# Moving the first layer's chunks and VectorE's two reads of x1 to other places in a four-slot group

## The chip, the cores and the metric

The kernel runs on one core of one Trainium2 chip. The metric is the device time of one launch in microseconds (us). TensorE (PE in the profile, with its weight loads as PEld) does the matmuls, VectorE is DVE, ScalarE is ACT, GpSimd is POOL, and SyncE (SP) issues most transfers.

## The reference

A batch of 1024 examples looks up 39 embeddings of 16 numbers each. Three layers of a compressed interaction network follow, each with 128 outputs, and then a small tower (400 to 512 to 256 to 1):

```python
x0 = e                                    # (1024, 39, 16)
for W in (f0, f1, f2):                    # xk starts as x0
    z = einsum('bfd,bgd->bfgd', x0, xk)   # all pairs of fields
    xk = einsum('bpd,pm->bmd', z, W)      # to 128 rows: x1, x2, x3
    # the sum of xk over d goes to the tower
h = relu(concat(sums, dense_ctx) @ W_top1 + b1)
y = relu(h @ W_top2 + b2) @ W_top3
```

## The kernel before, in words

The batch is cut into 8 tiles of 128 examples, a tile into 4 groups of 32 examples (512 columns of example and dimension), and a group into 4 slots of 128 columns. So there are 16 slots in a tile and 128 in all. Everything on TensorE, VectorE, ScalarE and GpSimd is issued in an order written out by hand: each engine has a function `body(t, first, left)` that walks over the 16 slots of a tile, and tables at the head of the file say behind which unit of which slot an extra piece of work stands. Engines meet only through semaphores. Each engine works through its own list in order, so an instruction that waits holds up everything behind it on that engine.

**The second layer** fills the slots. A slot has ten units (`unit`, L791 to L811), numbered 0 to 9; each handles four of the 39 fields (unit 9 three). A unit is three matmuls of x1's high and low parts with the high and low parts of the weights (L807, L808, L811), all into one of five PSUM banks, `ring`, at the unit's number modulo 5. Then the bank is read and multiplied by the first-layer inputs `x0r`: by VectorE for units 2, 5 and 8 (one instruction, L657), by ScalarE for units 0, 1, 3, 4, 6, 7, 9 (one instruction for each field, L516). TensorE may fill a bank again only when it was scaled: unit u of a slot waits for unit u - 5, and units 0 to 4 for units 5 to 9 of the slot before. So unit 3 of a slot waits for VectorE's scaling of unit 8 of the slot before, and unit 2 for ScalarE's scaling of unit 7. VectorE also sums each scaled slot in two halves (`sum_x2`, L674), one slot later, between its scalings: scaling of unit 2, first half, unit 5, second half, unit 8. ScalarE begins a slot only when the slot two before it is summed.

**The first layer** of the next group runs beside the second layer of this one. It has seven chunks (`first_layer`, L771 to L789), numbered 0 to 6, that add up in one bank, `x1_ps`. Even chunks are three matmuls with split operands (L786 to L788), odd ones one matmul in full fp32 (L779). `FIRST_LAYER_AT` says for each slot of a group behind which unit which chunk stands; `FIRST_LAYER_AT_FIRST` says it for the first group of the first tile. Chunk 0 waits until VectorE has read the bank's last content twice. When chunk 6 is done, ScalarE copies the bank to x1's high part (`high_x1`, L507, at `HIGH_X1_AT`), VectorE makes the low part from it (`low_x1`, L637, at `LOW_X1_AT`) and sums the bank for the tower (`sum_x1`, L644, at `SUM_X1_AT`). Such a place is a slot of the group and a unit (on ScalarE) or a step (on VectorE, where steps 0, 2 and 4 are the scalings of units 2, 5 and 8, and 1 and 3 the two half sums). The first unit of the next group needs both parts.

**Other work between the units:** one `gram` (two matmuls, L820) a slot, behind unit 3 in most slots; the transposes of the first-layer inputs behind unit 5 of a group's first slot (L766); and in every tile but the first the third layer of the tile before (L835), two matmuls behind each unit from unit 8 of slot 1 to unit 7 of slot 3. GpSimd makes the first layer's products and their split parts (L374, L385, L391) in the order of chunks, up to about two slots ahead, then `spread` (L403) for the gram, and issues the gathers. SP stores the gathered rows and reads them back shifted; the shift of a group waits until chunk 6 of the group two before is used (L311).

Behind the last slot come the tower's layers, the last gram and the last third layer. In the last group there is no first layer, and VectorE makes low parts of the tower's operands (L682) between its scalings; the first of GpSimd's copies for it (L422) waits for the last `sum_x1`.

Of the kernel before, what the change touches and what calls it, by code (L numbers as in the profile page):

```python
# [53 lines left out]
TAKES_IN_PHASE = ((0, 1, 2), (3, 4, 5), (6, 7), (8, 9))  # L54

PRODUCTS_IN_PHASE = ((0, 1), (2, 3), (4, 5), (6,))
FIRST_LAYER_AT_FIRST = {1: {4: 0, 7: 1}, 2: {0: 2, 2: 3, 4: 4, 6: 5, 8: 6}}
FIRST_LAYER_AT = ({1: 0, 4: 1, 7: 2}, {3: 3, 7: 4}, {2: 5, 5: 6}, {})
HIGH_X1_AT = (2, 9)
LOW_X1_AT = (3, 0)  # L60
SUM_X1_AT = (3, 2)
TURN_X0R_AT = {1: (0, 5), 2: (4, 5), 3: (8, 5), 0: (12, 5)}
COPY_X0R_AT = {1: (0, 6), 2: (4, 6), 3: (8, 6), 0: (12, 6)}

# [30 lines left out]
def cin_tower(nc, ids, bases, tables, ident, block_mask, w0a, w0b, w1, w2, dense_t, wt1, wt1d, bt1, wt2, bt2, wt3, out):  # L95
    with ExitStack() as ctx:
# [382 lines left out]
        def _(act):  # L479
# [8 lines left out]
            def copy_x0r(t, g):  # L488
                n = t * GROUPS + g
                act.wait_ge(x0r_turned, n + 1)  # L490
                if isinstance(n, int) and n < 2:
                    act.wait_ge(ones_set, 1)
                else:

                    act.wait_ge(vector_scaled, (n - 1) * SLOTS_G * NV)
                    act.wait_ge(spread_made, (n - 1) * SLOTS_G)
                nc.scalar.activation(x0r[:, g % 2, :, 0:FIELDS],
                                     misc_ps[:, 0:SLOTS_G * FIELDS].rearrange("p (j f) -> p j f", f=FIELDS),
                                     ACT.Copy).then_inc(x0r_copied, 1)

            def high_x1(t, g):
                n = t * GROUPS + g
                act.wait_ge(pairs_used, (n + 1) * CHUNKS)

                if not (isinstance(n, int) and n < 2):
                    act.wait_ge(unit_made, (n - 1) * SLOTS_G * UNITS)
                nc.scalar.activation(x1h[:, g % 2, :], x1_ps[:], ACT.Copy).then_inc(x1_high, 1)  # L507
# [32 lines left out]
            def body(t, first, left):  # L540
                for i in range(SLOTS):
# [6 lines left out]
                    for u in SCALAR_UNITS:  # L548
# [6 lines left out]
                        for gn in range(GROUPS):  # L555
# [3 lines left out]
                            if copy_x0r_at(gn, first) == (i, u):  # L559
                                copy_x0r(tn, gn)  # L560
                        if HIGH_X1_AT == (j, u) and (g + 1 < GROUPS or left):
                            high_x1(t + (g + 1) // GROUPS, (g + 1) % GROUPS)
# [43 lines left out]
        def _(dve):  # L606
# [25 lines left out]
            def low_x1(t, g):  # L632

                n = t * GROUPS + g
                dve.wait_ge(pairs_used, (n + 1) * CHUNKS)
                dve.wait_ge(x1_high, n + 1)
                nc.vector.tensor_tensor(x1l[:, g % 2, :], x1_ps[:], x1h[:, g % 2, :].bitcast(F32),  # L637
                                        ALU.subtract).then_inc(x1_low, 1)

            def sum_x1(t, g):  # L640

                n = t * GROUPS + g
                nb = GROUP_COLS // DIM
                nc.vector.tensor_reduce(S[:, 0, bass.ds(n * nb, nb)],  # L644
                                        x1_ps[:].rearrange("p (b d) -> p b d", d=DIM), AX.X, ALU.add
                                        ).then_inc(x1_low, 1)
# [49 lines left out]
            def body(t, first, left):  # L696
                for i in range(SLOTS):
# [5 lines left out]
                    for step in range(5):  # L703
# [6 lines left out]
                        if g + 1 < GROUPS or left:  # L710
                            if LOW_X1_AT == (j, step):
                                low_x1(t + (g + 1) // GROUPS, (g + 1) % GROUPS)
                            if SUM_X1_AT == (j, step):
                                sum_x1(t + (g + 1) // GROUPS, (g + 1) % GROUPS)
# [38 lines left out]
        def _(pe):  # L753
# [102 lines left out]
            def body(t, first, left):  # L856
                for i in range(SLOTS):
                    for u in range(UNITS):
# [12 lines left out]
                        g, j = divmod(i, SLOTS_G)  # L871
                        places = FIRST_LAYER_AT_FIRST.get(i, {}) if first and g == 0 else FIRST_LAYER_AT[j]
                        if u in places and (g + 1 < GROUPS or left):
# [128 lines left out]
```

## Time and profile before

| | us |
|---|---|
| median of 3 runs | 1314.53 (1313.37 to 1316.16) |
| the profiled execution | 1313.01 |
| span of its instructions | 1311.2 |
| PE busy | 1269.5 |
| VectorE busy | 1018.4 |
| ScalarE busy | 1011.6 |
| GpSimd busy | 920.8 |

A page of the profile gives busy times of one execution. Matmuls overlap in it and their ends are modelled, so TensorE's pace is read from the starts of its instructions. A view of waits adds up, for each instruction, the idle time before it and names what ended it; a timeline lists an engine's instructions in order of time.

### The profile page before, as it was taken

Reading aid. Unit: us, or ns where it says so; the run is one execution under the profiler, and the core shown is the slowest. Engines: PE = TensorE matmul, PEld = TensorE weight load, DVE = VectorE, ACT = ScalarE, POOL = GpSimd, SP = SyncE. Lnnn points to the kernel's source line nnn. Section 1 sums busy time; section 2 is a strip of 40 time slices with the busy share of each in tenths; the row PEclk is TensorE's granted clock in tenths of the full one; section 3 lists DMA queues with packets and bytes.
Section 4 is the critical chain, followed back from the end, with each engine's and each line's share of the span. In section 5 each row is a group of like instructions: output and inputs, shape, how many; then the busy total and the mean of one; then the engine's idle time right before and its main releaser. Section 6 shows DMA issues by size and latency. Waiting matters only on the chain. (4 is left out here: it accounts for less than half of the span.)

```text
span 1311.2 us, 21325 instructions
## 1 busy us (share of the span) xinstructions
PE 1269.5 (97%) x5748; PEld 998.1 (76%) x5748; DVE 1018.4 (78%) x769; ACT 1011.6 (77%) x3667; POOL 920.8 (70%) x962
## 2 busy tenths in 40 slices
PE   6889999999999999999999999999999999999988
PEld 6567777777787777877777777877778777877777
DVE  2568887788877887788877888788877888688991
ACT  1568887888868888688877888688887888778961
POOL 7688888588847887488875888488874888642200
PEclk9999999999999999999999999999999999999999
DMA  6515332123231222223221222212222232200100
GB/s 183 136 13 146 72 71 70 58 70 70 70 68 13 69 67 64 64 69 69 69 43 27 69 69 70 68 18 69 66 62 62 69 69 69 50 19 1 40 16 1
DMA packets 161932, 80.91 MB, mean 62 GB/s; under 512 B 139706, under 2 KB 146208, under 8 KB 161600
## 3 DMA queue, kind: packets, MB, share of 16 engines
q1 hardware_dynamic: 151460, 77.31, 22.5%
q0 software_dynamic: 10240, 2.58, 2.3%
q14 instruction: 57, 0.47, 0.1%
q8 instruction: 19, 0.31, 0.1%
q10 hardware_dynamic: 156, 0.24, 0.1%
HBM read 71.89 MB, written 8.20 MB: 61 GB/s over the span
## 5 line engine op out<-in xcount | busy, mean ns | idle before, releaser
L516 ACT ACTIVATE scaled<-ring,x0r 128x128 f32<-128x128 f32 x3456 | 959.7, 435 | 227.2 <-PE ring L811 213.2
L674 DVE TENSOR_REDUCE x<-scaled 128x64 f32<-128x2560 f32 x256 | 718.9, 2808 | 0.1
L807 PE MATMUL ring<-W1h,x1h 128*128 128x512 f32 (+1 forms) x1280 | 572.2, 447 | 18.2 <-DVE scaled L657 17.4
L811 PE MATMUL ring<-W1h,x1l 128*128 128x512 f32 (+1 forms) x1280 | 498.8, 390 | 0.0
L808 PE MATMUL ring<-W1l,x1h 128*128 128x512 f32 (+1 forms) x1280 | 498.2, 389 | 0.0
L657 DVE TENSOR_TENSOR scaled<-ring,x0r 128x512 f32<-128x512 f32 x384 | 262.1, 688 | 235.2 <-PE ring L811 231.1
L365 POOL DMA_INDIRECT emb<-in_tables,idx x320 | 310.3, 970 | 80.1 <-issue 76.2
L807 PEld LDWEIGHTS ring<-W1h,x1h 128*128 128x128 f32 x1280 | 241.2, 188 | 95.4 <-DVE scaled L657 29.6
L808 PEld LDWEIGHTS ring<-W1l,x1h 128*128 128x128 f32 x1280 | 241.9, 189 | 63.9 <-issue 20.9
L374 POOL TENSOR_TENSOR shifted<-shifted 117x512 f32<-117x512 f32 (+1 forms) x217 | 281.0, 1296 | 11.6 <-DMA shifted<-rows 10.3
L811 PEld LDWEIGHTS ring<-W1h,x1l 128*128 128x128 f32 x1280 | 240.6, 188 | 53.0 <-DVE x1l L637 0.4
L403 POOL TENSOR_TENSOR spread<-x0r,mask 128x320 f32<-128x320 f32 x128 | 95.1, 743 | 197.5 <-PE gram_ps L820 152.3
L391 POOL TENSOR_TENSOR pairs_l<-shifted,pairs_h 117x512 fp32r<-117x512 f32 x124 | 159.7, 1288 | 2.7
L779 PE MATMUL x_ps<-shifted,W 117*128 117x512 f32 (+1 forms) x200 | 103.1, 602 | 0.4 <-DVE shifted L629 0.4
L835 PEld LDWEIGHTS misc_ps<-gram,W 128*128 128x128 f32 x624 | 91.2, 190 | 14.4 <-issue 3.4
L820 PE MATMUL gram_ps<-spread,x 128*128 128x320 f32 x256 | 90.8, 436 | 6.3 <-POOL spread L403 4.8
L835 PE MATMUL misc_ps<-gram,W 128*128 128x128 f32 x624 | 92.3, 274 | 0.0
L385 POOL CAST pairs_h<-shifted 117x512 fp32r<-117x512 f32 x124 | 75.3, 607 | 0.3
L528 ACT ACTIVATE gram<-gram_ps 128x320 f32<-128x320 f32 x128 | 64.0, 500 | 8.0 <-PE gram_ps L820 8.0
L820 PEld LDWEIGHTS gram_ps<-spread,x 128*128 128x128 f32 x256 | 48.3, 190 | 18.8 <-issue 6.0
L779 PEld LDWEIGHTS x_ps<-shifted,W 117*128 117x128 f32 (+1 forms) x200 | 38.5, 193 | 15.4 <-issue 3.4
L786 PE MATMUL x_ps<-pairs_h,W0h 117*128 117x512 f32 x124 | 49.3, 397 | 0.6 <-POOL pairs_l L391 0.6
(75 smaller groups left out, 456.2 us busy)
## 6 DMA issues: line engine op xcount, KB each, us to landing
shifted<-rows SPq DMA_DIRECT2D x64, 468.0 KB
shifted<-rows SPq DMA_DIRECT2D x32, 702.0 KB
shifted<-rows SPq DMA_DIRECT2D x93, 78.0 KB
rows<-emb SPq DMA_DIRECT2D x96, 72.0 KB
emb<-in_tables,idx POOLq DMA_INDIRECT x320
W<-in_w SPq DMA_DIRECT2D x2, 2496.0 KB, 13.0
WT_raw<-in_wt SPq DMA_DIRECT2D x1, 768.0 KB, 4.3
rows<-emb SPq DMA_DIRECT2D x32, 18.0 KB
```

The costliest lines, as they stand in the source:

```text
L365: pool.indirect_dma_start(emb[0:lanes, g % 2, i, :], None, tables, bass.IndirectOffsetOnAxis(ap=idx[0:lanes, g, i:i + 1], axis=0)).then_in ...
L374: pool.tensor_tensor(shifted[0:height, g % 2, o + 1, :], shifted[0:height, g % 2, 0, :], shifted[0:height, g % 2, o + 1, :], ALU.mult).the ...
L391: pool.tensor_tensor(pairs_l[0:height, q, :], shifted[0:height, g % 2, o + 1, :], pairs_h[0:height, q, :].bitcast(F32), ALU.subtract).then ...
L516: last = nc.scalar.activation(scaled[:, i % 2, pair, :, j2], ring[u % RING][:, (f - a) * CROSS:(f - a + 1) * CROSS], ACT.Copy, scale=x0r[: ...
L657: nc.vector.tensor_tensor(scaled[:, i % 2, q:q + 2, :, :].rearrange("p q m j -> p q j m"), ring[u % RING][:].rearrange("p (q j m) -> p q j ...
L674: nc.vector.tensor_reduce(x2[:, i % X2_RING, cols], scaled[:, i % 2, :, cols, :].rearrange("p q m j -> p m q j"), AX.XY, ALU.add).then_inc ...
L779: mm = nc.tensor.matmul(x1_ps[:], W0[used, o, :], shifted[used, g % 2, o + 1, :], start=first, stop=last)
L807: nc.tensor.matmul(dst, x1h[:, g % 2, c], W1h[:, w], start=True, stop=False)
L808: nc.tensor.matmul(dst, x1h[:, g % 2, c], W1l[:, w], start=False, stop=False)
L811: nc.tensor.matmul(dst, x1l[:, g % 2, c], W1h[:, w], start=False, stop=True).then_inc(unit_made, 1)
L820: nc.tensor.matmul(gram_ps[:, 0:(FIELDS + 1) * SLOT_B], x2[:, i % X2_RING, :], spread[:, i % SPREAD_RING, :, :].rearrange("p f b -> p (f b)"),
L835: mm = nc.tensor.matmul(misc_ps[:, 0:TILE_B], W2[:, f, :], gram[:, f, :], start=(f == 0), stop=(f == FIELDS - 1))
```

## The change

The chunks of the first layer stand behind other units, in the same order; VectorE's low part goes from behind the scaling of unit 2 in a group's fourth slot to behind that of unit 8 in the third slot; its sum goes from behind the scaling of unit 5 to behind that of unit 8 in the fourth slot; ScalarE's high part goes from behind unit 9 to behind unit 6 of the third slot. Nothing is added or removed.

```diff
-FIRST_LAYER_AT_FIRST = {1: {4: 0, 7: 1}, 2: {0: 2, 2: 3, 4: 4, 6: 5, 8: 6}}
-FIRST_LAYER_AT = ({1: 0, 4: 1, 7: 2}, {3: 3, 7: 4}, {2: 5, 5: 6}, {})
-HIGH_X1_AT = (2, 9)
-LOW_X1_AT = (3, 0)
-SUM_X1_AT = (3, 2)
+FIRST_LAYER_AT_FIRST = {1: {4: 0, 6: 1, 8: 2}, 2: {0: 3, 1: 4, 2: 5, 4: 6}}
+FIRST_LAYER_AT = ({4: 0, 7: 1}, {1: 2, 4: 3, 7: 4}, {1: 5, 3: 6}, {})
+HIGH_X1_AT = (2, 6)
+LOW_X1_AT = (2, 4)
+SUM_X1_AT = (3, 4)
```

## Rows read from the trace of the kernel before

**Rows 1.** The page's first part: engine, busy us, share of the span, instructions.
```profile
PE 1269.5 (97%) x5748; PEld 998.1 (76%) x5748; DVE 1018.4 (78%) x769; ACT 1011.6 (77%) x3667; POOL 920.8 (70%) x962
```

**Rows 2.** Waits of the span: waiting, waited for, us in total, times, longest.
```profile
POOL spread L403 <- PE gram_ps L820: 152.3, 34, 18.0
...
PE ring L807 <- DVE scaled L657: 17.4, 27, 1.4
```

**Rows 3.** The same view of the last 111 us.
```profile
PE ring L807 <- DVE scaled L657: 3.8, 4, 1.4
```

**Rows 4.** Timeline, a group's first slot: start, us, engine, line, idle before.
```profile
618.89 0.39 PE L808 MATMUL ring<-W1l,x1h 128*128 128x512 f32 x1
...
619.13 0.40 PE L811 MATMUL ring<-W1h,x1l 128*128 128x512 f32 x1
...
619.35 1.28 DVE L657 TENSOR_TENSOR scaled<-ring,x0r 128x512 f32<-128x512 f32 x2
...
620.09 0.19 PEld L807 LDWEIGHTS ring<-W1h,x1h 128*128 128x128 f32 x1 [1.00 <-DVE scaled L657]
...
620.43 0.40 PE L808 MATMUL ring<-W1l,x1h 128*128 128x512 f32 x1
```

**Rows 5.** Timeline of VectorE, third and fourth slot of the group before it.
```profile
602.59 0.69 DVE L657 TENSOR_TENSOR scaled<-ring,x0r 128x512 f32<-128x512 f32 x1 [1.41 <-PE ring L811]
...
611.50 0.69 DVE L657 TENSOR_TENSOR scaled<-ring,x0r 128x512 f32<-128x512 f32 x1 [1.41 <-PE ring L811]
612.11 0.68 DVE L637 TENSOR_TENSOR x1l<-x_ps,x1h 128x512 fp32r<-128x512 f32 x1
612.71 2.81 DVE L674 TENSOR_REDUCE x<-scaled 128x64 f32<-128x2560 f32 x1
615.43 0.68 DVE L657 TENSOR_TENSOR scaled<-ring,x0r 128x512 f32<-128x512 f32 x1
616.03 0.68 DVE L644 TENSOR_REDUCE S<-x_ps 128x512 f32 x1
```

**Rows 6.** Timeline of PE, third slot: last matmuls of units 2 to 6.
```profile
602.16 0.39 PE L811 MATMUL ring<-W1h,x1l 128*128 128x512 f32 x1
...
603.71 0.40 PE L811 MATMUL ring<-W1h,x1l 128*128 128x512 f32 x1
...
604.94 0.40 PE L811 MATMUL ring<-W1h,x1l 128*128 128x512 f32 x1
...
605.64 0.39 PE L811 MATMUL ring<-W1h,x1l 128*128 128x512 f32 x1
...
607.04 0.40 PE L811 MATMUL ring<-W1h,x1l 128*128 128x512 f32 x1
```

**Rows 7.** Timeline, end of the third slot: ScalarE, and one weight load.
```profile
607.47 1.15 ACT L516 ACTIVATE scaled<-ring,x0r 128x128 f32<-128x128 f32 x4 [0.95 <-PE ring L811]
...
608.80 1.94 ACT L516 ACTIVATE scaled<-ring,x0r 128x128 f32<-128x128 f32 x7
...
610.37 0.19 PEld L807 LDWEIGHTS ring<-W1h,x1h 128*128 128x128 f32 x1
...
610.55 0.68 ACT L507 ACTIVATE x1h<-x_ps 128x512 fp32r<-128x512 f32 x1
```

**Rows 8.** First tile: stretch, its length, busy us by engine, granted PE clock.
```profile
68.00:70.00 2.00, 1.95 (x4) 1.50 (x5) 0.00 (x0) 0.00 (x0) 1.64 (x2) 0.50 0.08 8
70.00:72.00 2.00, 2.00 (x7) 1.52 (x7) 0.00 (x0) 1.15 (x4) 1.68 (x3) 0.66 0.06 4
```

**Rows 9.** Timeline, third slot of the first tile, around its longest wait.
```profile
62.69 2.51 POOL L374 TENSOR_TENSOR shifted<-shifted 117x512 f32<-117x512 f32 x2
...
62.88 0.40 PE L811 MATMUL ring<-W1h,x1l 128*128 128x512 f32 x1
...
68.05 1.40 PE L820 MATMUL gram_ps<-spread,x 128*128 128x320 f32 x2 [4.77 <-POOL spread L403]
```

**Rows 10.** Timeline of VectorE, last tile, unit 2 of its twelfth slot.
```profile
1222.57 0.69 DVE L657 TENSOR_TENSOR scaled<-ring,x0r 128x512 f32<-128x512 f32 x1 [1.48 <-PE ring L811]
```

## The prediction

> **What bounds the kernel now.** I began with the page's busy times: PE 97%, no other engine above 78% [rows 1]. So TensorE's list of work sets the pace, and what an edit can win is time in which that list stands still. The waits of PE come next: the largest line of the span is a unit's first matmul, held 27 times by a scaling on VectorE, 17.4 us [rows 2]; 4 of the 27, with 3.8 us, lie in the last 111 us [rows 3], where no first layer runs. That leaves 23, and their place is found in a timeline around one: they are unit 3 of a group's first slot, which needs VectorE's scaling of unit 8 of the fourth slot. There are 24 borders of groups without a third layer beside the fourth slot (into slots 8 and 12 of eight tiles, into slot 0 of seven, into slot 4 of the first); the one into slot 12 of the last tile belongs to the 4, so 23 it is.
>
> What one costs is read from starts, since the ends of matmuls are modelled. The last matmul of unit 2 starts at 619.13; the second matmul of unit 3 would follow two spacings later, 2 x 0.23 (three make the 0.70 between 604.94 and 605.64) at 619.60, and starts at 620.43: 0.83 us lost. The weight load that began the unit came at 620.09 in place of 619.13, 0.96 late, so 0.13 of a late load is absorbed. VectorE's scaling ended at 619.35 + 0.68 = 620.03: 0.06 from its end to the load [rows 4, 5, 6].
>
> Why is that scaling late? In the fourth slot TensorE has no chunk, and VectorE has more than in any other: from unit 2's scaling at 611.50 it goes without a gap through low part, half sum, unit 5, sum of x1, half sum, unit 8. Before 611.50 it had idled 1.41 us for TensorE [rows 5]. So the chain that ends at the stall starts at unit 2 of the fourth slot.
>
> **The change part by part.** Steps of VectorE by starts: scaling 0.61, low part 0.60, half sum 2.72, scaling 0.60; the sum of x1 has the low part's duration (0.68), so 0.60 too [rows 5].
>
> (a) Low part and sum leave the chain in front of unit 8: 611.50 + 0.61 + 2.72 + 0.60 + 2.72 = 618.16 in place of 619.35; it ends at 618.84 and releases the load at 618.90.
>
> (b) Chunk 0 leaves its place in front of unit 2 of the first slot. It is an even chunk: 607.04 - 605.64 - 0.70 = 0.70 [rows 6]. TensorE wants its load that much earlier, at 619.13 - 0.70 = 618.43. So the load is still 0.47 late, 0.34 after the absorbed 0.13. The stall goes from 0.83 to 0.34; it doesn't vanish.
>
> (c) The low part's new place must be free. Chunk 5 (odd: 603.71 - 602.16 - 0.70 = 0.85) now comes before unit 2 of the third slot, so VectorE starts there at 602.59 + 0.85 = 603.44. Unit 5's scaling may follow at 606.77; chunk 6 now comes before unit 5, whose last matmul starts at 605.64 + 0.70 and ends 0.39 later at 606.73, just in time. Unit 8's scaling is at 603.44 + 0.61 + 2.72 + 0.60 + 2.72 = 610.09, the low part at 610.69, VectorE is free at 611.29, and unit 2 of the fourth slot is wanted at 611.50 [rows 5, 6]. It fits, with 0.21 to spare. I cost it at nothing; uncovered it is 0.60 a group.
>
> (d) ScalarE's high part now stands before unit 7. Today unit 7's four instructions end three of 0.26 before 608.80 + 1.94, at 609.96 (steps of 0.26: four from 607.47 to the gram copy before 608.80). The high part adds 0.49 (610.55 + 0.68, less 610.74, when the instruction in front ends), so 610.45 and a release at 610.51. Unit 2 of the fourth slot loads at 610.37: 0.14 late, 0.13 absorbed [rows 7]. I take 0.02 lost. Below, it is 0; above, the whole row of the high part, 0.68 in place of 0.49, gives 0.21. The value is by the rows of this very place. The low part asks for the high part at 610.69, over a us after its end.
>
> (e) The other moves: every chunk keeps its matmuls, only neighbours change. Nothing lost by the 0.70 above, which is three bare spacings; at worst one weight load of 0.19 for a pair of new neighbours, at best as much gained. GpSimd, which waits for chunk 0 before it overwrites its operands, meets a place three units later; it has 152.3 us of waiting for grams to absorb that [rows 2]. SP's shift transfers wait for chunk 6, now two units earlier, and start up to 1.4 us sooner. Chunk 0 needs the sum done: 618.76 + 0.68, long before unit 4 is through.
>
> A border therefore gains 0.83 - 0.34 - 0.02 = 0.47. Twenty-two of them (the first tile's own first border apart): **10.3 us**.
>
> (f) First tile, third slot. TensorE waits 4.77 us for GpSimd's spread before the gram, and chunks 4, 5 and 6 come behind it. After the change 4 and 5 come before it: GpSimd has chunk 4's parts when the products that start at 62.69 begin, and chunk 5's product 1.3 later [rows 9]. 0.70 + 0.85 = 1.55 us of work go into the wait. About 2 us of idleness stay (chunk 4 can't start before 62.8, then chunk 4, unit 2, chunk 5, unit 3: 3 us, to 66). Behind today's wait the granted clock is 0.50 for the two us to 70, and 0.66 on average to 72 [rows 8]: 1.95 + 1.36 = 3.3 us at 1.2 GHz, which at 2.4 would be half as long. If the shorter idleness leaves the clock up, 1.65 more. With 0.47 at its border: **3.7 us**. No row shows the clock after idleness of 2 us, so the bounds of the clock's part are 0 and 1.65; I take 1.65, as TensorE still works in what is now the middle of the empty stretch.
>
> The Trainium skill (TensorE: Matmul & The Clock Gate, Part 1) says that the throttled clock is the default and activity releases it; by that the drop is the idleness's doing, which rows 8 and 9 agree with, and whether the shorter one is enough to bring it is the rival below.
>
> (g) The end. From 1222.57 VectorE sets the pace to the last gram [rows 10]. The low part leaves that chain: **0.6 us**, less the 0.02. The last sum comes 2.7 us later (a half sum and a scaling go in front of it, the low part goes away: 2.72 + 0.60 - 0.60), and GpSimd's first copy with it; VectorE asks for that copy a whole slot later, so nothing.
>
> Sum: 10.3 + 3.7 + 0.6 = 14.6 us. The profiled execution took 1313.0, so 1298.4; from the median, 1.5 above it, 1300.0.
>
> **The rivals.**
>
> *Unit 2 of the fourth slot is held a little.* (c) and (d) are within 0.2 of holding it, by VectorE or ScalarE. Held 0.2 a border, the gain is 0.27: 22 x 0.2 = 4.4 less, 1304.4. For: margins of 0.21 and 0.13. Against: both are read at the place itself.
>
> *The clock drops in the first tile all the same.* 1.65 less: 1301.7.
>
> *The low part doesn't fit.* Then unit 2 is scaled 0.60 later, the stall is 0.94 in place of 0.83 (chunk 0 gone, only the sum won), and 22 borders lose 0.13 each, 2.9, against the 3.7 of the first tile: 1313.7, no change. For: the idle 1.41 shrinks by 0.85 for chunk 5. Against: (c)'s 0.21.
>
> *Slower: ScalarE comes late to unit 6 of the third slot.* Chunk 6 now stands before unit 4, which ScalarE scales 0.70 later; the idle 0.95 before unit 6 shrinks to 0.39 (604.94 + 0.40 + 0.70 and four steps of 0.26 make 607.08, and unit 6 is taken up at 607.47) [rows 6, 7]. If ScalarE loses all 0.95 and runs 0.95 late, the high part pushes unit 7 and TensorE stands 0.95 more at unit 2 of the fourth slot: 22 x (0.95 - 0.47) = 10.6 worse, less the 4.3 of (f) and (g): 1320.8. It decides from a lateness of 14.6 / 22 = 0.66. Against: the 0.39 that is left.
>
> **How the numbers follow.** Forecast 0.68, held unit 0.13, clock drop 0.07, low part 0.07, late ScalarE 0.05. The runs before spread 1313.4 to 1316.2, so 1.4 each way. The range goes from 1300.0 less that and less the best cases of (d) and (e), about 2, to the held unit plus 1.4 and one exposed load in some borders: 1296.5 to 1307. The two last rivals stay outside. A difference under 0.2% (2.6 us) can't be told from none. Faster 0.88, same 0.07, slower 0.05.
>
> **What would show it.** Waits of PE on VectorE's scaling: still 27 or so, at 0.34 by starts, in the same place. VectorE: low part directly behind unit 8, then a short idle time before unit 2 of the fourth slot. PE's gram in the first tile idles about 2 us, and the clock there is 1.00. The prediction is wrong if unit 2 of the fourth slot waits by more than 0.1, or if unit 3 of the first slot waits as long as today.

## The result and the profile after

The changed kernel takes 1300.98 us (median of 6 runs, 1300.45 to 1303.58), the one before 1315.34 beside it (6 runs, 1313.37 to 1316.16): a ratio of 0.9896, 95% interval 0.9884 to 0.9909. The forecast was 1300.0, 1296.5 to 1307. The profiled execution took 1301.06, its span is 1299.2 (before: 1313.01 and 1311.2).

The waits of the changed kernel, over the span (waiting, waited for, us, times, longest):

```profile
PEld ring L807 <- DVE scaled L657: 17.8, 28, 1.9
...
PEld ring L807 <- ACT scaled L516: 5.8, 27, 0.2
...
PE ring L807 <- DVE scaled L657: 3.8, 4, 1.4
```

The line of the matmuls that stood at 17.4 us, 27 times, in [rows 2] is down to 4: three in the last tile and one in the first (into its slot 4). Read alone, it says that the stall is gone nearly everywhere. It isn't: the weight loads in front of these matmuls still wait 28 times. What is left of the matmul's own idle time, whose ends are modelled, falls under what this view counts. Starts tell it. The same border as in [rows 4, 5, 7], in the timeline of the changed kernel:

```profile
600.50 0.63 ACT L507 ACTIVATE x1h<-x_ps 128x512 fp32r<-128x512 f32 x1
...
601.82 0.39 PE L808 MATMUL ring<-W1l,x1h 128*128 128x512 f32 x1
...
602.05 0.40 PE L811 MATMUL ring<-W1h,x1l 128*128 128x512 f32 x1
602.21 0.19 PEld L807 LDWEIGHTS ring<-W1h,x1h 128*128 128x128 f32 x1 [0.21 <-ACT scaled L516]
...
602.39 0.68 DVE L637 TENSOR_TENSOR x1l<-x_ps,x1h 128x512 fp32r<-128x512 f32 x1
...
602.55 0.39 PE L808 MATMUL ring<-W1l,x1h 128*128 128x512 f32 x1
...
603.22 0.69 DVE L657 TENSOR_TENSOR scaled<-ring,x0r 128x512 f32<-128x512 f32 x1
603.83 2.81 DVE L674 TENSOR_REDUCE x<-scaled 128x64 f32<-128x2560 f32 x1
...
606.55 0.68 DVE L657 TENSOR_TENSOR scaled<-ring,x0r 128x512 f32<-128x512 f32 x1
...
607.15 2.81 DVE L674 TENSOR_REDUCE x<-scaled 128x64 f32<-128x2560 f32 x1
...
609.88 0.68 DVE L657 TENSOR_TENSOR scaled<-ring,x0r 128x512 f32<-128x512 f32 x1
609.92 0.40 PE L808 MATMUL ring<-W1l,x1h 128*128 128x512 f32 x1
...
610.15 0.40 PE L811 MATMUL ring<-W1h,x1l 128*128 128x512 f32 x1
610.48 0.68 DVE L644 TENSOR_REDUCE S<-x_ps 128x512 f32 x1
610.62 0.19 PEld L807 LDWEIGHTS ring<-W1h,x1h 128*128 128x128 f32 x1 [0.51 <-DVE scaled L657]
...
610.96 0.39 PE L808 MATMUL ring<-W1l,x1h 128*128 128x512 f32 x1
```

The low part stands at 602.39 in front of unit 2's scaling at 603.22; with its step of 0.60, VectorE is free 0.23 us before that. From 603.22 on, the chain is scaling, half sum, scaling, half sum, scaling and nothing else. The sum is behind it at 610.48. The load of unit 3 comes at 610.62 in place of 610.15; L808 to L808 is 1.04 in place of 0.70, so 0.34 are lost, where it was 0.83. At the 23 borders of the forecast the loss is 0.33 or 0.34 in eighteen and 0.40 or 0.41 in four (0.90 before); at the first tile's own border it is 0.89 in place of 1.13.

A whole tile is read from the same transposes one tile apart. In the kernel before and in the changed one (timeline of PE, both):

```profile
660.00 0.44 PE L766 MATMUL misc_ps<-eye,shifted 39*128 39x39 f32 x4
...
812.73 0.44 PE L766 MATMUL misc_ps<-eye,shifted 39*128 39x39 f32 x4
```

```profile
649.93 0.44 PE L766 MATMUL misc_ps<-eye,shifted 39*128 39x39 f32 x4
...
801.46 0.44 PE L766 MATMUL misc_ps<-eye,shifted 39*128 39x39 f32 x4
```

152.73 against 151.53: 1.20 a tile, not the 3 x 0.47 = 1.41 of the forecast. The missing 0.21 is a wait that the change brought, in slot 4 of seven tiles (changed kernel, timeline, slot 4):

```profile
690.88 0.52 ACT L528 ACTIVATE gram<-gram_ps 128x320 f32<-128x320 f32 x1
...
691.17 0.40 PE L811 MATMUL ring<-W1h,x1l 128*128 128x512 f32 x1
691.51 0.30 PEld L820 LDWEIGHTS gram_ps<-spread,x 128*128 128x128 f32 x2 [0.38 <-issue]
```

The gram behind unit 4 needs ScalarE's copy of the gram before, which ends at 690.88 + 0.52 = 691.40; its load comes at 691.51 in place of 691.17. The row names no releaser, so that it is the copy is an inference here; the last two experiments try it. Chunk 0, which used to stand in front of the gram, had covered that copy.

In the first tile (changed kernel, timelines of PE, VectorE and GpSimd; then stretch, its length, busy us of PE, PEld, VectorE, ScalarE and GpSimd, granted PE clock, DMA share and GB/s), where [rows 8, 9] were:

```profile
64.48 2.81 DVE L674 TENSOR_REDUCE x<-scaled 128x64 f32<-128x2560 f32 x1
...
64.91 0.40 PE L811 MATMUL ring<-W1h,x1l 128*128 128x512 f32 x1
...
66.51 0.73 POOL L403 TENSOR_TENSOR spread<-x0r,mask 128x320 f32<-128x320 f32 x1
...
67.38 0.78 PE L820 MATMUL gram_ps<-spread,x 128*128 128x320 f32 x2 [2.07 <-DVE x L674]
```

```profile
68.00:70.00 2.00, 2.00 (x10) 1.50 (x8) 0.00 (x0) 1.11 (x4) 1.39 (x3) 1.00 0.04 4
70.00:72.00 2.00, 2.00 (x12) 1.54 (x11) 1.71 (x2) 0.48 (x3) 1.82 (x3) 1.00 0.09 8
```

The wait is 2.07 in place of 4.77, and the clock stays at 1.00 (2.4 GHz). What ends the wait is now VectorE's half sum, at 64.48 + 2.81 = 67.29, just behind GpSimd's spread, at 66.51 + 0.73 = 67.24. At the end the changed kernel's execution has a stretch at the lower level that the other one did not have (the same view; changed, then before, about the same work):

```profile
1278.00:1280.00 2.00, 2.00 (x7) 1.50 (x6) 0.00 (x0) 0.00 (x0) 0.00 (x0) 0.50 0.00 0
```

```profile
1290.00:1292.00 2.00, 2.00 (x16) 1.85 (x16) 0.00 (x0) 0.00 (x0) 0.00 (x0) 1.00 0.00 0
```

That costs this one profile about 1.5 us: at the last unit of the last slot it is 13.49 us ahead of the profile before (timelines of PE, before, then changed), and at the end of the span 12.0.

```profile
1261.70 0.34 PE L811 MATMUL ring<-W1h,x1l 128*128 128x384 f32 x1
```

```profile
1248.21 0.34 PE L811 MATMUL ring<-W1h,x1l 128*128 128x384 f32 x1
```

### The profile page after: what moved, and what is told of

The parts are those of the page before. It is cut to its first block and busy times, and to the rows that moved or that the text cites. A ratio compares the mean times of both kernels' runs of the same rounds, so it can differ in the third digit from the quotient of the medians.

```text
span 1299.2 us, 21325 instructions
## 1 busy us (share of the span) xinstructions
PE 1271.1 (98%) x5748; PEld 995.5 (77%) x5748; DVE 1016.4 (78%) x769; ACT 1016.8 (78%) x3667; POOL 920.2 (71%) x962
## 5 line engine op out<-in xcount | busy, mean ns | idle before, releaser
L808 PE MATMUL ring<-W1l,x1h 128*128 128x512 f32 (+1 forms) x1280 | 497.5, 389 | 0.0
L808 PEld LDWEIGHTS ring<-W1l,x1h 128*128 128x128 f32 x1280 | 241.8, 189 | 61.2 <-issue 20.7
L786 PE MATMUL x_ps<-pairs_h,W0h 117*128 117x512 f32 x124 | 58.4, 471 | 2.7 <-POOL pairs_l L391 2.7
L788 PE MATMUL x_ps<-pairs_l,W0h 117*128 117x512 f32 x124 | 49.1, 396 | 0.0
```

What stands on the lines that cost most here:

```text
L808: nc.tensor.matmul(dst, x1h[:, g % 2, c], W1l[:, w], start=False, stop=False)
```

## The experiments

The theory was that of the prediction: VectorE's chain from unit 2 of a group's fourth slot releases unit 3 of the next first slot, the low part could go into idle time in front of that chain, and chunk 0 in front of unit 3 had been cover. Rival A says that the denser chunks help because transfers and products start sooner; B that VectorE's shorter chain is all; C that the sum's move carries half of the gain. Each edit stands against the kernel before or the changed one as named.

**Chunks alone** (the kernel before, with the two new tables of chunks).

```diff
-FIRST_LAYER_AT_FIRST = {1: {4: 0, 7: 1}, 2: {0: 2, 2: 3, 4: 4, 6: 5, 8: 6}}
-FIRST_LAYER_AT = ({1: 0, 4: 1, 7: 2}, {3: 3, 7: 4}, {2: 5, 5: 6}, {})
+FIRST_LAYER_AT_FIRST = {1: {4: 0, 6: 1, 8: 2}, 2: {0: 3, 1: 4, 2: 5, 4: 6}}
+FIRST_LAYER_AT = ({4: 0, 7: 1}, {1: 2, 4: 3, 7: 4}, {1: 5, 3: 6}, {})
 HIGH_X1_AT = (2, 9)
 LOW_X1_AT = (3, 0)
```

> Only the two tables of chunk places are the new ones; high part, low part and sum stay where they were. Theory (VectorE's chain from unit 2 of the fourth slot sets unit 3 of the next group's first slot, and chunk 0 in front of it was cover): TensorE wants that unit 0.70 us earlier and is released when it was before, so the stall grows from 0.83 to 1.53 at 23 borders, +16; a gram in slot 4 of seven tiles waits 0.2 more, +1.4; the first tile keeps its 3.1. From 1315.3: about 1329.7. Rival A (the denser chunks are what helps, because transfers and GpSimd's products start sooner): about the changed kernel's 1301.

1329.81 us (4 runs), ratio 1.0116 (1.0090 to 1.0142). Its waits, the line that was 17.4:

```profile
PE ring L807 <- DVE scaled L657: 33.5, 27, 1.6
```

By starts, the loss at unit 3 is 1.53 at most borders, as forecast. Rival A falls: by themselves the new chunk places are a loss.

**Reads alone** (the kernel before, with the three new places of high part, low part and sum, and the first tile's new table).

```diff
-FIRST_LAYER_AT_FIRST = {1: {4: 0, 7: 1}, 2: {0: 2, 2: 3, 4: 4, 6: 5, 8: 6}}
+FIRST_LAYER_AT_FIRST = {1: {4: 0, 6: 1, 8: 2}, 2: {0: 3, 1: 4, 2: 5, 4: 6}}
 FIRST_LAYER_AT = ({1: 0, 4: 1, 7: 2}, {3: 3, 7: 4}, {2: 5, 5: 6}, {})
-HIGH_X1_AT = (2, 9)
-LOW_X1_AT = (3, 0)
-SUM_X1_AT = (3, 2)
+HIGH_X1_AT = (2, 6)
+LOW_X1_AT = (2, 4)
+SUM_X1_AT = (3, 4)
```

> High part, low part and sum are moved, and the first tile's chunks; the chunks of all other groups stay where they were, chunk 0 behind unit 1 of the first slot. Theory: chunk 0 must wait until the sum is done, which is now behind unit 8 of the fourth slot; the sum ends at about 619.44 in the old trace's time and chunk 0's load is wanted at 617.72, so TensorE loses about 1.65 there in place of 0.83 at unit 3: +0.82 at 23 borders is +18.9, +1.4 for slot 4 of seven tiles, -0.6 at the end, -3.1 in the first tile. About 1332. Rival A (denser chunks help): about 1312, the first tile's gain alone. Rival B (all of the gain is VectorE's shorter chain, 0.83 a border): about 1292.

1332.99 us (4 runs), ratio 1.0134 (1.0109 to 1.0160). Its waits of PE, the first line:

```profile
PE x_ps L786 <- DVE S L644: 33.7, 23, 2.0
```

That is chunk 0, held 23 times until VectorE has summed the bank; at these borders unit 3 waits no more. Rival B falls: where chunk 0 keeps its place, the sum's place behind unit 8 costs more than the shorter chain gives. Each half of the change (the first tile's table is in both) is slower than the kernel before, and together they are faster.

**Low part alone** (the kernel before, with high and low part moved and the first tile's new table).

```diff
-FIRST_LAYER_AT_FIRST = {1: {4: 0, 7: 1}, 2: {0: 2, 2: 3, 4: 4, 6: 5, 8: 6}}
+FIRST_LAYER_AT_FIRST = {1: {4: 0, 6: 1, 8: 2}, 2: {0: 3, 1: 4, 2: 5, 4: 6}}
 FIRST_LAYER_AT = ({1: 0, 4: 1, 7: 2}, {3: 3, 7: 4}, {2: 5, 5: 6}, {})
-HIGH_X1_AT = (2, 9)
-LOW_X1_AT = (3, 0)
+HIGH_X1_AT = (2, 6)
+LOW_X1_AT = (2, 4)
 SUM_X1_AT = (3, 2)
```

> High part and low part are moved, and the first tile's chunks; the sum and all other chunks stay. Theory: the low part goes into idle time, 0.60 off the chain at 23 borders, and chunk 0 stays as cover, so the stall is 0.23 in place of the changed kernel's 0.33 and no gram in slot 4 is held: 1315.3 - 13.8 - 0.6 - 3.1 = 1297.8, some 3 below the changed kernel: the sum's move and chunk 0's together cost more than they bring. Rival A (denser chunks help): about 1312. Rival C (the sum's move carries its share of the gain, 0.60 a border): about 1311 to 1313.

1298.44 us (4 runs), ratio 0.9874 (0.9851 to 0.9898). The interval overlaps with that of the changed kernel, so it isn't shown to be the faster of the two. The waits and starts bear the forecast out:

```profile
PEld ring L807 <- DVE scaled L657: 15.3, 28, 1.9
```

against 17.8 in the changed kernel; the loss at unit 3 is 0.23 by starts at most borders, and slot 4's gram isn't held. So the sum's move together with chunk 0's brings nothing: all of the gain is there without them. C falls here.

**Low part back** (the changed kernel, with the low part in its old place).

```diff
-LOW_X1_AT = (2, 4)
+LOW_X1_AT = (3, 0)
```

> The changed kernel with the low part back behind unit 2 of the fourth slot; everything else as changed. Theory: 0.60 comes back onto VectorE's chain, the stall at unit 3 of the next first slot goes from 0.33 to 0.93 at 23 borders, +13.8, and 0.6 at the end: 1301.0 + 14.4 = 1315.4, no gain over the kernel before. Rival C (the sum's move carries its share of the gain): at most half of that back, about 1308.

1317.23 us (10 runs), ratio to the kernel before 1.0015 (1.0000 to 1.0030); by starts the loss at unit 3 is 0.92 to 0.93 at most borders. Taking this one move back takes back all of the gain: the low part's 0.60 us a border is what the change lives on. C falls here too.

**First tile** (the changed kernel, with chunks 4 to 6 of the first tile behind the gram).

```diff
-FIRST_LAYER_AT_FIRST = {1: {4: 0, 6: 1, 8: 2}, 2: {0: 3, 1: 4, 2: 5, 4: 6}}
+FIRST_LAYER_AT_FIRST = {1: {4: 0, 6: 1, 8: 2}, 2: {0: 3, 3: 4, 4: 5, 5: 6}}
```

> The changed kernel with chunks 4, 5 and 6 of the first tile's third slot behind the gram again (behind units 3, 4 and 5). Theory: the 1.55 us of chunks 4 and 5 come out of the wait for the gram, TensorE then idles about 4.4 us and the granted clock drops to its lower level behind it, worth 1.65: 1301.0 + 3.2 = 1304.2, and the profile shows 0.50 in the two us behind the gram. Rival D (the clock's drop in the trace of before had nothing to do with the length of the idle time): 1302.6 and a clock of 1.00 there.

1305.55 us (4 runs), ratio 0.9925 (0.9899 to 0.9952): 4.6 above the changed kernel by the medians, though the two intervals just overlap. The wait at the gram and the clock behind it, of this kernel:

```profile
PE gram_ps L820 <- POOL spread L403: 4.7, 1, 4.7
```

```profile
68.00:70.00 2.00, 2.00 (x5) 1.43 (x5) 0.00 (x0) 0.00 (x0) 1.39 (x3) 0.50 0.04 4
70.00:72.00 2.00, 2.00 (x6) 1.28 (x4) 0.00 (x0) 0.90 (x4) 1.83 (x3) 0.50 0.11 8
```

The clock drops behind the longer wait, as forecast, and for longer. But the kernel with the low part alone has the changed kernel's first tile, a wait of 2.08 in it, and this:

```profile
68.00:70.00 2.00, 2.00 (x6) 1.52 (x6) 0.00 (x0) 0.12 (x1) 1.70 (x2) 0.63 0.07 8
70.00:72.00 2.00, 2.00 (x6) 1.32 (x4) 0.00 (x0) 1.02 (x4) 1.69 (x3) 0.51 0.05 4
```

So about 2 us of idleness brought the drop in one profile and not in another. Of the eight profiles with this chunk table in the first tile, whose wait at the gram is 1.95 to 2.08, the clock falls behind it in three (this one, low part back, and the last kernel below) and stays at 1.00 in five; in or behind the two waits of 4.7 and 4.8 it falls both times. That speaks against D, but two profiles with the long wait don't settle it. Nor does the shorter wait keep the clock up each time, as the prediction took it.

**Gram early** (the changed kernel, with the gram of the first slots of groups 0, 2 and 3 behind unit 2).

```diff
-GRAM_AT = {i: ((i + 2) % SLOTS, 3) for i in range(SLOTS)} | {1: (4, 4), 2: (4, 8)}
+GRAM_AT = {i: ((i + 2) % SLOTS, 3 if (i + 2) % SLOTS_G else 2) for i in range(SLOTS)} | {1: (4, 4), 2: (4, 8)}
```

> The changed kernel with the gram in the first slots of groups 0, 2 and 3 behind unit 2 in place of unit 3, so 0.53 us of matmuls stand in front of the held unit. Theory (0.33 is left there because VectorE's release comes after TensorE has run out of other work): the stall goes to 0 at 22 borders, 1301.0 - 7.3 = 1293.7. The gram needs the half sum that ends 0.13 before it is wanted. Rival E (TensorE is held by its own list, not by the release): 1301.

1295.27 us (4 runs), ratio 0.9855 (0.9832 to 0.9878). The waiting loads fall from 28 to 5:

```profile
PEld ring L807 <- DVE scaled L657: 6.2, 5, 1.9
```

So the 0.34 that the change left was a release too late for TensorE's list, and 0.53 us of matmuls in front of the unit cover it: by starts unit 3 loses nothing at these borders. Rival E falls.

**Gram early, and slot 4's gram later** (`1: (4, 5)` in place of `1: (4, 4)` in the table above).

> As gram_early, and slot 4's first gram goes from behind unit 4 to behind unit 5. Theory (in seven tiles that gram waits 0.2 for ScalarE's copy of the gram before, because chunk 0 no longer stands in front of it; in the first tile 0.65): a further 1.4 + 0.65 off, 1291.6. Rival F (the 0.2 there is not the copy but a load exposed between the gram and chunk 0): no change against gram_early.

1293.87 us (5 runs), ratio 0.9855 (0.9830 to 0.9881): 1.4 below gram early by the medians, which these intervals don't separate. The held gram of slot 4 is gone from the starts (units 5 and 6 together take 0.20 less), so it was a wait that one unit more covers, as the copy's is, and not an exposed load (F falls). In time that doesn't show, and the forecast of 1291.6 was too low: in the first slot of five of the eight tiles unit 5 is now held 0.15 to 0.57 by ScalarE's scaling of unit 0: the next wait in line. Why ScalarE is late there was not tried.

**Low part alone, gram early** (the low part's kernel with the same table as gram early).

> As low_only (sum and chunks in their old places, low and high part moved), with the gram of the first slots behind unit 2. Theory: its stall of 0.23 goes to 0 at 22 borders, 1298.4 - 5.1 = 1293.3, the same list for TensorE as in gram_both without a held gram, so within 2 of it. Rival E: 1298.

1295.24 us (5 runs), ratio 0.9844 (0.9821 to 0.9867). It and the two before it, 1293.9 to 1295.3, beat both the kernel before and the changed one and can't be told from each other. (In one tile of this kernel unit 5 is held in the same way, for 0.65.)

## Why the prediction was right

(a) and (b): a stall of 0.83 was to become 0.34, and is read as 0.34 (0.33 at most borders). That chunk 0 was cover worth 0.70 is shown by the chunks alone (1.53), that the low part is worth 0.60 by putting it back (0.93).

(c): the low part was to fit with 0.21 to spare; 0.23 are left. Had it not fitted, the time would have been about that of the kernel with the low part back, 1317; that rival was put at 1313.7, which counted the first tile's own border as won (0.47) and so was about half a us too low.

(d): unit 2 of the fourth slot was to lose 0.02. ScalarE's release at 602.21 is 0.16 late, where 0.14 was forecast; 23 of the 27 waits of that line above are this one. From 601.82 to 602.55 the second matmuls of units 1 and 2 stand 0.73 apart in place of 0.70, so 0.03 are lost here, and 0.03 to 0.05 at all 23.

The 22 borders: 0.46 each in the two profiles, from unit 9 of a group's third slot to unit 9 of the next group's second, so that the chunk which went from one slot to the next drops out; 0.47 was forecast.

(e) was wrong in one place. I asked what neighbours a chunk gets and who waits for it, and not what it had covered where it stood: chunk 0 was in front of slot 4's gram, and its going cost 0.21 in seven tiles, 1.5 us. I had seen that gram in the trace, but priced chunk 0's cover only at the large stall.

(f): TensorE's wait of 2.07 is the forecast's 2, though VectorE's half sum ends it and not the spread alone. At the end of the fourth slot of the first tile the changed profile is 3.79 ahead; 0.67 of it is an earlier start of GpSimd's chain, with which the edit has nothing to do (its spread ends at 67.24 in place of 67.90), so 3.1 against 3.2 without the border. (The profile before also has a stretch at the lower level from 34 us, granted 0.50 up to 36, which the changed one hasn't. Its first unit starts 2 us later, but both then wait for GpSimd at chunk 0, so this costs nothing here.) But 1.65 of this was the clock, and that part is luck, as the low part's kernel shows.

(g): 0.46 at the last border, 0.58 forecast. The sum's later place was to cost nothing: GpSimd's first copy for the tower waits 24.1 us for it in place of 21.3, and VectorE's work on it comes no later in its chain.

So the profile's 12.0 us are 0.67 + 3.12 + 22 x 0.464 + 0.48 (the first tile's own border) + 0.46 - 1.46 (slot 4) - 1.5 (clock in the tail). The medians differ by 14.4, where the sum was 14.6 and lacked the 1.5 of slot 4. What lies between is of the size of the clock's chance stretches (1.5 to 1.65 each), and the runs don't part it further: that the median came within 1 us of the forecast, with 1.5 us overlooked, is in part luck.

What would have shown it wrong in the waits was ill chosen: it named 27 waits of PE, and the view of PE shows 4, as it doesn't count what is short. The weight loads' line has them. The other sign, a wait of more than 0.1 at unit 2 of the fourth slot, didn't say of what: the load is 0.16 late, and the matmuls lose 0.03.

## What to carry to other kernels

When an engine of fixed order is late, look for the idle time in front of the chain that ends in the stall, and move work across it; behind the stall is a second best. Moving the late engine's work and the early engine's cover at once can cancel: price each by itself, here +14 and +17 us alone and -14 together, and the low part's move without the rest gives as much as the whole. A piece of work that goes away from a place may have covered a wait there that no view lists, because it was covered.

## What the runs showed of the hardware

TensorE's lower clock level (0.50 granted) turns up in stretches of 3 to 7 us behind a wait, in some profiles and not in others: in the first tile at about 68 us in three of eight with the same wait of 2 us, and in the tail, behind a wait of about 0.8 us and sixteen matmuls of one column (L919), in eight of all ten, not in the kernel before and not with the low part back, which have the same wait. The runs' scatter goes with it in part: the five runs of the last kernel take 1291.09 at a mean granted clock of 1.000, 1293.23 and 1295.24 at 0.997, and 1296.14 and 1296.21 at 0.996 and 0.995; but gram early with slot 4's later takes 1293.48 at 0.996 and 1293.51 at 0.999.

Of a weight load that its unit's wait makes late, 0.13 us cost TensorE nothing: at 602.21 the load is late by 0.16 (it would have come with the last matmul of the unit before, at 602.05), and 0.03 is lost; at 610.62 it is late by 0.47, and 0.34 is lost.
